# A four-layer recurrent stack: gate seeds fetched in three pieces, one wait moved on VectorE, TensorE's step counters advanced inside a product

### Which function is being tuned?

```python
# layer 0
next_h = tanh(prev_h @ Wh + (x_t @ Wx + b))
# layer 1
weights = softmax(einsum('bd,bsd->bs', cond, x) / sqrt(512), axis=0);  y = x * weights[..., None]
# layer 2
out = tanh(einsum('bsi,hi->bsh', x, W_ih) + (cond @ W_hh.T + b_hh + b_ih)[:, None, :])
# layer 3, CHUNK_SIZE = 4
do_prop = ((t + 1) % CHUNK_SIZE == 0) & (t < T - 1)
def step(h, inp):
    x_t, prop = inp
    comb = concatenate([x_t, h], axis=-1)
    z = sigmoid(comb @ Wz + bz)
    r = sigmoid(comb @ Wr + br)
    comb2 = concatenate([x_t, r * h], axis=-1)
    h_cand = tanh(comb2 @ Wh + bh)
    h_new = (1.0 - z) * h + z * h_cand
    h_next = where(prop, tanh(h_new @ Wp + bp), h_new)
    return (h_next, h_new)
# each layer's output is added to its input: x = x + layer(x)
```

### What does the change do?

SyncE fetches the gate seeds in three pieces (steps 0 to 3, 4 to 7, 8 to 15; 12 transfers a chunk instead of 8). The first goes as soon as the rows are spilled, the second after the first half of `rh` of step 15, the third after that of step 3 of the next iteration; these waits stand in place of those for the seeds' consumption. ScalarE waits for a piece at steps 0, 4 and 8. VectorE's wait for an earlier output (`y_ready`) goes from ahead of the transposition of r to ahead of the subtraction that begins a step. The two register additions behind each pair of steps go between the first and the second quarter (k = 0 and k = 1) of the second step's last product.

```diff
--- before.py
+++ after.py
@@ -45,6 +45,7 @@
 GROUPS = STEPS // PROP
 HALF = STEPS // 2
 AHEAD = STEPS * LAG
+GATE_PIECES = ((0, PROP), (PROP, HALF), (HALF, STEPS))
 KH = KT // 2
 W = P // 2
 PARTS = 3
@@ -202,7 +203,7 @@
 
         rnn_spilled, gates_spilled, seeds_clear = sem("rnn_spilled"), sem("gates_spilled"), sem("seeds_clear")
         rnn_fetched = [sem("rnn_fetched_0"), sem("rnn_fetched_1")]
-        gates_fetched = [sem("gates_fetched_0"), sem("gates_fetched_1")]
+        gates_fetched = [sem("gates_fetched_%d" % first) for first, _ in GATE_PIECES]
         y_ready, x3_ready = sem("y_ready"), sem("x3_ready")
 
         def after(engine, semaphore, count):
@@ -293,16 +294,21 @@
                     sp.dma_start(rnn_seeds[b:P:QUAD, steps, :], rnn_spill.rearrange("(j t b) n -> j t b n", j=NJ, b=B)[:, steps, b, :])\
                       .then_inc(rnn_fetched[half], 16)
 
-            def fetch_gates(chunk, half):
-                steps = slice(HALF * half, HALF * (half + 1))
-                sp.wait_ge(gates_spilled, 16 * (chunk + 1))
-                for seeded in (r_seeded, z_seeded, c_seeded):
-                    after(sp, seeded, STEPS * chunk - STEPS + HALF * (half + 1))
+            def fetch_gates(chunk, piece, gru_step=None):
+
+
+
+                first, last = GATE_PIECES[piece]
+                steps = slice(first, last)
+                if piece == 0:
+                    sp.wait_ge(gates_spilled, 16 * (chunk + 1))
+                if gru_step is not None:
+                    sp.wait_ge(rh_ready[0], gru_step + AHEAD)
                 for b in range(B):
                     for gates, row in ((slice(0, 2), b), (slice(2, 3), PARTS * b)):
                         sp.dma_start(gates_seeds[row:P:QUAD, steps, gates, :],
                                      gates_spill.rearrange("(j t b) g n -> j t b g n", j=NJ, b=B)[:, steps, b, gates, :])\
-                          .then_inc(gates_fetched[half], 16)
+                          .then_inc(gates_fetched[piece], 16)
 
 
             sp.wait_ge(rnn_in_product, 1)
@@ -327,15 +333,21 @@
                     sp.dma_start(x_mid[:, :, :], xT[i, :, :, :]).then_inc(x_mid_loaded, 16)
                 if next_rnn(i):
                     spill_rnn(i + 1)
+                if gru:
+                    fetch_gates(i - LAG, 2, STEPS * (i - LAG) + PROP - 1)
+                if next_rnn(i):
                     fetch_rnn(i + 1, 0)
                 if mid:
+                    if gru:
+
+                        sp.wait_ge(rh_ready[0], STEPS * i + PROP)
+                    for piece in range(3):
+                        after(sp, gates_fetched[piece], 16 * 2 * B * (i - 1))
                     sp.wait_ge(rc_rows_done, i)
                     sp.wait_ge(z_rows_done, i)
-                    for half in range(2):
-                        after(sp, gates_fetched[half], 16 * 2 * B * (i - 1))
                     sp.dma_start(gates_spill, gates_rows[:, :, :]).then_inc(gates_spilled, 16)
                     fetch_gates(i - 1, 0)
-                    fetch_gates(i - 1, 1)
+                    fetch_gates(i - 1, 1, STEPS * (i - LAG) + STEPS - 1 if gru else None)
                 if next_rnn(i):
                     fetch_rnn(i + 1, 1)
                 if gru:
@@ -466,11 +478,11 @@
                                                 start=False, stop=(k == KT - 1), skip_group_check=True)
                 return last
 
-            def product_in_parts(psum, state_parts, w_parts):
-
-
-
-                for k in range(KT):
+            def product_in_parts(psum, state_parts, w_parts, tiles=range(KT)):
+
+
+
+                for k in tiles:
                     for q in range(PARTS):
                         for j in range(NJ):
                             last = nc.tensor.matmul(psum[QUAD * j:QUAD * j + PARTS * B, 0:P], state_parts(k), w_parts[:, k, j, q, :],
@@ -545,7 +557,7 @@
             def rows_of(words):
                 return words.rearrange("p q b -> p (q b)")
 
-            def step(rnn, gru, t, u):
+            def step(rnn, gru, t, u, advance=None):
 
 
                 if gru:
@@ -558,7 +570,13 @@
                     if not gru:
                         pe.wait_ge(l_seeded, t + 1)
                     after(pe, l_ready, t)
-                    product_in_parts(ps_l, lambda k: rows_of(top_halves(l_state[:, k, :, :])), rnn_h_parts).then_inc(l_product, 1)
+                    state = lambda k: rows_of(top_halves(l_state[:, k, :, :]))
+                    product_in_parts(ps_l, state, rnn_h_parts, range(0, 1))
+                    if advance is not None:
+                        advance()
+                    product_in_parts(ps_l, state, rnn_h_parts, range(1, KT)).then_inc(l_product, 1)
+                elif advance is not None:
+                    advance()
 
             def propagation(g):
 
@@ -595,11 +613,13 @@
             for register, value in turns.items():
                 pe.reg_mov(register, value)
 
+            def two_steps_on():
+                pe.reg_add(even, even, 2)
+                pe.reg_add(odd, odd, 2)
+
             def pair_of_steps(rnn):
                 step(rnn, True, even, 0)
-                step(rnn, True, odd, 1)
-                pe.reg_add(even, even, 2)
-                pe.reg_add(odd, odd, 2)
+                step(rnn, True, odd, 1, two_steps_on)
 
             def next_group():
                 pe.reg_add(stop, stop, PROP)
@@ -750,6 +770,7 @@
                 t = STEPS * (i - LAG) + u
                 h = entering(u)
                 dve.wait_ge(state_ready[1], t + AHEAD)
+                after(dve, y_ready, t - 1)
                 tt(part(h, 1), part(h, 0), part_top(h, 0), ALU.subtract).then_inc(h_rest_done, 1)
                 if rnn_behind(i, u):
                     rnn_T(i, u - 1)
@@ -768,7 +789,6 @@
                         rnn_pre(i, u - 1)
                     if gru:
 
-                        after(dve, y_ready, t - 1)
                         transpose_piece(0, r_product, ps_r, R_AT, r_T, r_T_done, t + 1)
                         if rnn_behind(i, u):
                             rnn_pre(i, u - 1)
@@ -852,8 +872,9 @@
 
             def seed_gate(i, u, gate, psum, T_done, seeded):
 
-                if u % HALF == 0:
-                    act.wait_ge(gates_fetched[u // HALF], 16 * 2 * B * (i - LAG + 1))
+                for piece, (first, _) in enumerate(GATE_PIECES):
+                    if u == first:
+                        act.wait_ge(gates_fetched[piece], 16 * 2 * B * (i - LAG + 1))
                 after(act, T_done, STEPS * (i - LAG) + u)
                 if gate == 2:
                     seed(psum, gates_seeds[:, u, gate, :]).then_inc(seeded, 1)
```

### Where does the old version spend its time?

One profiled execution on the slowest core, in us unless ns is written; L12 is line 12 of the kernel. 1 busy time (PEld: TensorE's weight loads), 2 busy tenths in 40 slices (PEclk: granted clock), 3 DMA queues, 4 the chain that ended last, 5 costly groups with the idle time before them and its releaser, 6 DMA issues.

```text
span 8020.0 us, 1075499 instructions
## 1 busy us (share of the span) xinstructions
PE 7833.1 (98%) x488504; PEld 7272.5 (91%) x488504; DVE 5797.7 (72%) x32189; ACT 4387.8 (55%) x26367; POOL 1875.3 (23%) x8458
## 2 busy tenths in 40 slices
PE   6999999999999999999999999999999999999998
PEld 5999999999999999999999999999999999999987
DVE  4777777777777777777777777777777777777766
ACT  2555555555555555555555555555555555555554
POOL 2222222222222222222222222222222222222221
PEclk7999999999999999999999999999999999999999
DMA  2000000000000000000000000000000000000000
GB/s 72 11 11 13 12 11 11 13 12 11 11 14 11 11 11 14 11 11 11 14 11 11 12 13 11 11 12 13 11 11 12 13 11 11 13 12 11 11 11 9
DMA packets 151746, 105.04 MB, mean 13 GB/s; under 512 B 17025, under 2 KB 150529, under 8 KB 150529
## 3 DMA queue, kind: packets, MB, share of 16 engines
q1 hardware_dynamic: 151680, 104.21, 4.2%
HBM read 62.20 MB, written 41.94 MB: 13 GB/s over the span
## 4 chain that ended last, share of the span: by engine, by line
PE 97%; DVE 1%; issue 1%; ACT 0%; POOL 0%; DMA 0%; SPq 0%; POOLq 0%; DVEq 0%
PE ps_r L487 25%; PE ps_c L487 24%; PE ps_l L476 18%; PE ps_z L476 17%; PE ps_mid L454 7%; PE ps_p L465 6%; DVE p_T L690 1%; ACT h_odd L931 0%; DVE ps_c L694 0%; DVE l_T L690 0%; POOL l_state L379 0%; POOL l_state L383 0%; DMA rnn_h<-w_rnn_h 0%; ACT l_state L873 0%; DVE l_pre L740 0%
## 5 line engine op out<-in xcount | busy, mean ns | idle before, releaser
L487 PE MATMUL ps_c<-c_h,rh 128*2 128x64 f32 x131072 | 2235.1, 219 | 14.3 <-issue 12.1
L487 PEld LDWEIGHTS ps_c<-c_h,rh 128*2 128x2 f32 x131072 | 1843.2, 84 | 116.0 <-issue 14.1
L902 ACT ACTIVATE r_tanh<-ps_r 128x4 f32<-128x4 f32 x4096 | 709.6, 173 | 2221.9 <-DVE ps_r L694 2216.4
L476 PE MATMUL ps_l<-rnn_h_parts,l_state 128*6 128x128 bf16 x98304 | 1798.6, 220 | 51.5 <-POOL l_state L383 47.0
L694 DVE STREAM_TRANSPOSE ps_r<-ps_r 128x64 f32<-128x64 f32 x4096 | 1079.3, 265 | 701.5 <-PE ps_r L487 635.3
L476 PEld LDWEIGHTS ps_l<-rnn_h_parts,l_state 128*6 128x6 bf16 x98304 | 1518.6, 86 | 70.8 <-ACT ps_l L841 51.1
L487 PE MATMUL ps_r<-r_h,h_odd 128*2 128x64 f32 x65536 | 1125.1, 219 | 87.2 <-ACT h_odd L931 82.4
L379 POOL TENSOR_TENSOR l_state<-l_state 128x8 f32<-128x8 f32 x2048 | 412.9, 202 | 3261.7 <-ACT l_state L873 3261.7
L694 DVE STREAM_TRANSPOSE ps_c<-ps_c 128x64 f32<-128x64 f32 x4096 | 1052.8, 262 | 161.6 <-PE ps_c L487 40.4
L487 PE MATMUL ps_r<-r_h,h_even 128*2 128x64 f32 x65536 | 1152.0, 219 | 13.4 <-DVE h_even L822 8.0
L487 PEld LDWEIGHTS ps_r<-r_h,h_odd 128*2 128x2 f32 x65536 | 942.7, 85 | 243.0 <-ACT h_odd L931 98.3
(11 more groups left out here) (101 smaller groups left out, 10046.5 us busy)
## 6 DMA issues: line engine op xcount, KB each, us to landing
gates_spill<-gates_rows SPq DMA_DIRECT2D x128, 192.0 KB, 1.9
gates_seeds<-gates_spill SPq DMA_DIRECT2D x512, 32.0 KB
x_next<-xT SPq DMA_DIRECT2D x128, 64.0 KB, 1.8
x_mid<-xT SPq DMA_DIRECT2D x128, 64.0 KB, 1.8
rnn_spill<-rnn_rows SPq DMA_DIRECT2D x128, 64.0 KB, 1.6
rnn_seeds<-rnn_spill SPq DMA_DIRECT2D x512, 16.0 KB
gates_seeds<-gates_spill SPq DMA_DIRECT2D x512, 16.0 KB
y_out<-y SPq DMA_DIRECT2D x128, 64.0 KB, 1.6
```

The source lines that it names most:

```text
L476: last = nc.tensor.matmul(psum[QUAD * j:QUAD * j + PARTS * B, 0:P], state_parts(k), w_parts[:, k, j, q, :], start=False, stop=(k == KT - 1 ...
L487: last = nc.tensor.matmul(pair[QUAD * j:QUAD * j + B, n, at:at + W], stationary(k), w[:, k, P * j + W * n:P * j + W * (n + 1)], start=Fals ...
L902: nc.scalar.activation(r_tanh[:, k, :], r_T[n][:, :, 0:B], ACT.Tanh, scale=0.5).then_inc(r_tanh_done[n], 1)
```

### What were the times without the change?

| | |
|---|---|
| median of three runs | 8024.46 us (8020.84 to 8026.06) |
| the profiled execution | 8022.06 us, span 8020.0 us |
| PE (TensorE matmul) busy | 7833.1 us, 98% |
| PEld (its weight loads) busy | 7272.5 us, 91% |
| DVE (VectorE), ACT (ScalarE), POOL (GpSimd) busy | 72%, 55%, 23% |
| chain of work that ended last | PE 97%, DVE 1%, issue 1% |
| ScalarE's seed of `ps_r` waiting for `gates_seeds` | 12.1 us in 57 waits |
| `ps_r` product waiting for ScalarE's tanh after a propagation | 82.4 us in 133 waits |
| mean granted clock of TensorE | 0.995 |

### Did it help?

Faster: a run takes 1.7% less time than it did.

The changed kernel takes 7890.6 us (median of four runs, 7887.93 to 7890.81) against 8024.8 us before: a ratio of 0.9832, 95% interval 0.9818 to 0.9847, 134 us less.

The account below looks back on a forecast made before the run. The prediction took TensorE to bound the kernel, its products standing in 97% of the chain of waits. It summed 8024 - 54 (fetch) - 25 (loop turn) = 7945 us, with a range of 7885 to 7995 us.

Parts of the forecast that it names:

- The fetch: Gate fetch beside step 15: exposed loss falls from 1.03 to 0.6 us in each of some 126 chunks, gaining 54 us.
- The strongest way to slower: Gate fetch: loss goes with transfer count, unhidden; twelve cost 1.55 us, kernel about 8065 us; slower by over 0.2%: 0.05.
- The turn of the loop: Pair loop's branch: 0.12 us lost in each of 511 groups; moving the additions gives back under half, 25 us.
- The moved wait: VectorE's wait, met long before, lands where z's product has little but some slack: counted 0.
- ScalarE's waits for seeds: ScalarE's seed waits, 12.1 us, end mostly under TensorE's work: counted 0.

### Why was the prediction right in its result, and where its steps missed?

The kernel went from 8024.8 to 7890.6 us (ratio 0.9832), where I had forecast 7945 us, 7885 to 7995 us. It came out 6 us inside the fast end, because one term was left at nothing and one was too small; that the range still held owes to its width. The main cause is that TensorE, the limit in both kernels (97% of the chain), lost time at three separate places and now loses less at each. The gain is three parts of nearly the same size, each measured with that part alone in the kernel before: the gate fetch 49 us (7975.5 us), the moved wait of VectorE 50 us (7975.0 us), the register additions 49 us (7976.1 us). Together they would give 148 us; the whole gave 134 us. Against the forecast the fetch was 5 us short, the additions gave 24 us more, the wait 50 us more, and the overlap of the three took 13 us.

**The fetch: right.** I said that the eight transfers of the gate seeds hold TensorE up in step 15, that the propagation behind it hides a fetch, and put the gain at 54 us. Step 15 fell from 4.12 to 3.55 us with the fetch alone, some 0.2 us came back in steps 3 and 14, and the gain was 49 us. What stays exposed is 0.39 us in step 15 and those 0.2 us, as much as I had estimated (0.6 us); the loss to begin with was a little smaller, 0.96 us over an ordinary step as a mean, where the one chunk that I read shows 1.03 us. It is the place that gives: with the three pieces issued at the old place the kernel took 8058.9 us, 34 us more than before, and with the old halves and only the second one moved it took 7953.1 us, 72 us less. The strongest way to slower was that the loss goes with the number of transfers, 0.13 us each. That isn't how it went: with twelve at the old place step 15 took 4.01 us, not more than with eight. The 34 us came by another path. Issuing took 6.77 us instead of 4.50 us, the store of the output left SyncE's queue later, GpSimd waited for it, and TensorE for GpSimd, 0.25 us at the start of each chunk.

**The turn of the loop: mechanism right, size wrong.** I saw 0.83 us across the branch and 0.71 us inside a pair, kept more than half of the difference for the branch, and counted 25 us. With the additions moved and nothing else, the turn took 0.73 us, with the branch still there, and the kernel gained 49 us, about 39 us at the turns and the rest mostly by a shorter step 15 (4.12 to 3.97 us), which isn't explained. The error was to divide the gap between the two. The branch is the larger of them, 0.20 us where it is taken against 0.10 us for the additions, but TensorE's sequencer stands 0.24 us ahead of its engine at this point, and only what exceeds that shows. With both, 0.12 us shows; without the additions 0.02 us. Behind step 3, with the additions but the branch not taken (0.07 us), nothing shows: the propagation follows the last product after 0.71 us, as r does inside a pair. The Trainium skill, "Advanced Engine Details and Errata", Control Flow Timing, gives about 108 ns for a compare-and-branch; this trace has 0.07 us for one that is not taken and 0.20 us for one that is.

**The moved wait: this step failed.** I counted 0 for VectorE's wait for an earlier output, because it is met long before and moves to where VectorE has a little slack. It gave 50 us. The wait stood second on the first transposition of r, beside the wait for the product itself. Without it the transposition started 0.81 us behind r instead of 0.88 us, and all that hangs on it (tanh, `rh`, c) with it: c came 1.53 us behind r instead of 1.60 us. In an ordinary step most of this is given back, since the second half of `rh` now holds c up (c to the last product 0.87 us instead of 0.84 us) and the new state is only just in time (0.73 us instead of 0.71 us); what stays is 0.02 to 0.04 us in nine of a chunk's 16 steps. The proof is a copy of the same long-met wait put ahead of the transposition of c in the changed kernel. It delayed that one by 0.07 us and cost 60 us (7950.4 against 7890.6 us). The Trainium skill, "Perfetto Trace Analysis", Identifying Dependency Chains, says that an instruction that waits on several engines may get a separate semaphore instruction with the further condition ahead of it. The trace agrees: in the kernel before, such an instruction of 21 ns stood ahead of the transposition of r in 2046 steps. It carried the wait for the product, the late one, and the transposition started 0.067 us behind its start. At the subtraction, where the wait now stands, the separate instruction carries the long-met wait and is done before the state is ready, so it costs nothing: the subtraction starts 0.035 us behind the scan's end in both kernels. Whether the two waits ahead of the transposition, written in the other order, would have given the same was not run.

**ScalarE's waits for seeds: right as far as shown.** I counted 0 for them. They fell from 12.1 to 0.2 us, and they weren't in the chain.

**Why the whole is 13 us less than its parts.** Mostly in step 15. Alone, the three parts shorten it by 0.57, 0.07 and 0.15 us, 0.80 us in all; together they shorten it by 0.70 us (4.12 to 3.42 us). The wait and the additions seem to have won part of theirs from the time that the fetch took from TensorE, and this can be won only once. At 0.10 us in each of 126 chunks that is 13 us. The other steps don't cancel out exactly, and this account is argued from the steps' lengths, not isolated by a run.

What stays open is by what means a fetch slows TensorE's issue. It isn't the bytes: in the kernel before, the spill of 192 KB moved 195 GB/s between 4056 and 4057 us at a DMA share of 0.54, and the r product that started in it (4056.11) kept its 0.89 us, while the fetch at 46 to 48 GB/s and a share of 0.17 stretched r to 1.19 us. It isn't the clock either, which was 1.00.

```profile
4056.00:4057.00 1.00, 1.00 (x80) 0.89 (x69) 0.66 (x5) 0.23 (x2) 0.21 (x1) 1.00 0.54 195
```

The Trainium skill, "Runtime: NRT & Kernel Launch", Instruction fetch mechanics, says that an engine's sequencer fetches its next instructions through a DMA queue of its own while it runs. This trace speaks against that as the cause. The profile records such queues, 66 packets over the whole execution of the kernel before (the first two lines), but between 3000 and 5000 us it has only the kernel's own transfers (the third line), and step 15 is slow in every chunk there.

```profile
q8 instruction: 36, 0.59, 0.0%
q14 instruction: 30, 0.24, 0.0%
...
q1 hardware_dynamic: 37944, 23.77, 3.9%
```

The propagation mostly kept its 0.77 us beside a fetch, but not always: with the additions alone moved it took 0.80 to 0.86 us behind step 15 in nearly every chunk. Whether that is the fetch isn't shown.

### What carries over to other kernels?

A wait that has long been met is not free on an instruction that starts a dependent chain: leave that instruction the one wait that it truly ends on, and put the others on an earlier instruction. Look in the trace which of two waits the separate semaphore instruction carries; it cost time here where that was the late one. Look for idle stretches of the bounding engine that recur, and issue transfers so that they land in them; move whole transfers there before cutting them, since each cut adds one, and what is queued behind them goes out later. Register work behind the last product of a loop adds to the taken branch and showed up at the turn as soon as both outlasted the sequencer's lead; between two products of a long run it cost nothing.

### What did the runs show of the hardware that I had not expected?

- A second, met wait delayed a VectorE transposition by 0.07 us (0.88 against 0.81 us on r, 0.91 against 0.84 us on c), where a separate semaphore instruction of 21 ns carried the late wait; where it carried the met one, on the subtraction, the delay was nothing.
- A compare-and-branch of TensorE's sequencer took 0.20 us taken and 0.07 us not taken, two register additions 0.10 us. The sequencer stood 0.24 us ahead of its engine at the end of the pair loop, and only the excess showed: 0.12 us with both, 0.02 us with the taken branch alone, nothing with the additions and the branch not taken.
- A fetch of 192 KB cost SyncE 4.50 us in 8 transfers and 6.77 us in 12. The longer one delayed the store queued behind it, and by way of GpSimd cost TensorE 0.25 us a chunk; step 15, beside the fetch, was no slower (4.01 against 4.12 us).
- A strided fetch at 46 to 48 GB/s stretched a product's loads from 0.89 to 1.19 us, while a spill at 195 GB/s left them at 0.89 us.
